# The first head's masked matrix made block by block while G is evacuated, in an SSD layer of a four-layer image network

## The edit

`turn_inputs(0)` and the scaling of head 0 are placed ahead of G. G goes through three PSUM slots (banks 0 to 5) instead of four, and the two slots for transposed inputs are banks 6-7 for even heads and 4-5 for odd ones. For head 0 the product E * GT is made by DVE in six parts between the evacuations: the first three blocks after block 3, then one block after each further evacuation, and the last at the end, each signalled on a new semaphore `m_parts`. `outputs(0)` waits for the whole of G to be evacuated and for the parts as it comes to them. The later heads keep their order.

```diff
+                def scale_inputs(n):
+
+                    j = n // ND
+                    dve.wait_ge(xt_ps, b * HEADS + (n + 1))
+                    if n >= 2:
+                        dve.wait_ge(y3_ready, b * HEADS + (n - 1))
+                    v.tensor_tensor(XT[:, n % 2, :].rearrange("p (s q) -> p s q", s=SB),
+                                    banks(6 - 2 * (n % 2)).rearrange("p (s q) -> p s q", s=SB),
+                                    DTS[:, j * SB:(j + 1) * SB].unsqueeze(2).to_broadcast([128, SB, 128]),
+                                    ALU.mult).then_inc(xt_ready, 1)
+
+                def mask(first, last):
+
+                    at = slice(TRI[first], TRI[last + 1])
+                    dve.wait_ge(g_kept, b * SB + (last + 1))
+                    ins = v.tensor_tensor(EE[0][:, at], EE[0][:, at], GT[:, at], ALU.mult)
+                    ins.then_inc(m_parts, 1)
+
+                scale_inputs(0)
                 for s in range(SB):
                     dve.wait_ge(g_ready, b * SB + (s + 1))
-                    g, at = banks(2 * (s % 4)), TRI[s]
+                    g, at = banks(2 * (s % 3)), TRI[s]
                     ins = v.tensor_tensor(GT[:, at:at + 128], g[:, 128 * s:128 * s + 128], TRIM[:, :], ALU.mult)
                     if s < SB - 1:
                         ins = v.tensor_copy(GT[:, at + 128:TRI[s + 1]], g[:, 128 * s + 128:T])
                     ins.then_inc(g_kept, 1)
+                    if s == 3:
+                        dve.wait_ge(e_ready, b * HEADS + 1)
+                        mask(0, 2)
+                    elif s > 3:
+                        mask(s - 1, s - 1)
+                mask(SB - 1, SB - 1)
...
-                for n in range(HEADS):
...
+                for n in range(1, HEADS):
+                    scale_inputs(n)
                     dve.wait_ge(e_ready, b * HEADS + (n + 1))
                     v.tensor_tensor(EE[n % 3], EE[n % 3], GT, ALU.mult).then_inc(m_ready, 1)
-                    if n >= 1:
-                        collect(n - 1)
+                    collect(n - 1)
                 collect(HEADS - 1)
...
+                def turn_inputs(n):
+
+                    j, k = n // ND, n % ND
+                    if n >= 2:
+                        pe.wait_ge(xt_ready, b * HEADS + (n - 1))
+                    elif n == 1:
+                        pe.wait_ge(g_kept, b * SB + 6)
...
+                        ins = nc.tensor.transpose(banks(6 - 2 * (n % 2))[:, 128 * s:128 * s + 128],
+                                                  x[:, 128 * s:128 * s + 128], IDENT[:, :])
+                    ins.then_inc(xt_ps, 1)
+
+                turn_inputs(0)
                 for s in range(SB):
-                    if s >= 4:
-
-                        pe.wait_ge(g_kept, b * SB + (s - 3))
+                    if s >= 3:
+
+                        pe.wait_ge(g_kept, b * SB + (s - 2))
...
+                def outputs(n):
+
+                    if n == 0:
                         pe.wait_ge(g_kept, b * SB + SB)
...
-                    pe.wait_ge(m_ready, b * HEADS + (n + 1))
+                    else:
+                        pe.wait_ge(m_ready, b * (HEADS - 1) + n)
...
+                            if n == 0:
+                                pe.wait_ge(m_parts, b * (SB - 2) + max(s - 1, 1))
...
-                for n in range(HEADS):
+                for n in range(1, HEADS):
                     turn_inputs(n)
-                    if n >= 1:
-                        outputs(n - 1)
+                    outputs(n - 1)
                 outputs(HEADS - 1)
```

More of the change, by code:

```diff
@@ L292, in build @@
         m_ready = sem("m_ready")
+        m_parts = sem("m_parts")
         y3_ready = sem("y3_ready")
@@ L1176, in _ @@
                 stage_end(pe, b, 5)
+                def turn_inputs(n):
[4 more added lines that the diff above has]
+                        pe.wait_ge(g_kept, b * SB + 6)
+                    if k:
+                        pe.wait_ge(xj_ready, b * (HD * 3) + (3 * j + k))
+                    x = XJ[:, k - 1, :] if k else XC[:, j, :]
+                    for s in range(SB):
+                        ins = nc.tensor.transpose(banks(6 - 2 * (n % 2))[:, 128 * s:128 * s + 128],
+                                                  x[:, 128 * s:128 * s + 128], IDENT[:, :])
+                    ins.then_inc(xt_ps, 1)
+                turn_inputs(0)
                 for s in range(SB):
-                    if s >= 4:
-                        pe.wait_ge(g_kept, b * SB + (s - 3))
+                    if s >= 3:
+                        pe.wait_ge(g_kept, b * SB + (s - 2))
                     for h in range(2):
@@ L1186, in _ @@
                         for c in range(2):
-                            ins = mm(PS[:, 2 * (s % 4) + h, lo - HALF * h:HALF], BCAT[:, c, 128 * s:128 * s + 128],
+                            ins = mm(PS[:, 2 * (s % 3) + h, lo - HALF * h:HALF], BCAT[:, c, 128 * s:128 * s + 128],
                                      CCAT[:, c, lo:hi], c == 0, c == 1)
                     ins.then_inc(g_ready, 1)
[L1190 to L1195, removed]
-                        pe.wait_ge(g_kept, b * SB + SB)
[L1197 to L1205, removed]
-                    pe.wait_ge(m_ready, b * HEADS + (n + 1))
+                def outputs(n):
+                    if n == 0:
+                        pe.wait_ge(g_kept, b * SB + SB)
+                    else:
+                        pe.wait_ge(m_ready, b * (HEADS - 1) + n)
                     pe.wait_ge(xt_ready, b * HEADS + (n + 1))
```

## The program it belongs to

```python
Lmat = jnp.exp(_segsum(Ac))
Y_diag = jnp.einsum('bclhn,bcshn,bhcls,bcshp->bclhp', Ch, Bh, Lmat, Xc)
...
out_y = _ssd(Xh * dts_full[..., None], dts_full * As[None, None, :], Bg, Cg, CHUNK)
out_y = out_y + Ds[None, None, :, None] * Xh
```

## Where the time went without the edit

| what | value |
| --- | --- |
| time, median of 3 runs | 4563.8 us (4550.32 to 4563.87) |
| the profiled execution | 4553.3 us, its span 4551.5 us |
| PE busy | 3616.4 us (79%) |
| DVE busy | 3295.0 us (72%) |
| ACT busy | 2912.2 us (64%) |
| POOL busy | 2829.5 us (62%) |
| mean granted PE clock | 0.933 |

### Profiler output for the unedited kernel

The page is one execution under the profiler, slowest core; times in us unless marked ns, Lnnn a source line. Parts: engine busy times, 40 slices in busy tenths (PEclk is TensorE's granted clock), DMA queues, the critical chain, the costliest instruction groups (busy, mean ns, idle before and its releaser), DMA issues.

```text
span 4551.5 us, 30487 instructions
## 1 busy us (share of the span) xinstructions
PE 3616.4 (79%) x8480; PEld 1520.2 (33%) x8480; DVE 3295.0 (72%) x2124; ACT 2912.2 (64%) x2043; POOL 2829.5 (62%) x1405
## 2 busy tenths in 40 slices
PE   4888888889488888888948888888884888888888
PEld 1333333344133333334413333333441333333344
DVE  6888876176788887617678888761767888876275
ACT  5999963053599996305359999630536999963053
POOL 4999984120499998412049999841204999984120
PEclk7999999899699999989969999998996999998899
DMA  1222230000122223000012222200001222220000
GB/s 49 88 91 86 92 94 0 1 0 2 47 88 93 92 87 91 0 1 0 5 45 88 93 93 90 88 0 1 0 7 43 88 92 93 93 85 0 1 0 7
DMA packets 63262, 229.17 MB, mean 50 GB/s; under 512 B 8660, under 2 KB 9480, under 8 KB 61544
## 3 DMA queue, kind: packets, MB, share of 16 engines
q1 hardware_dynamic: 63080, 227.04, 14.9%
HBM read 223.34 MB, written 3.67 MB: 50 GB/s over the span
## 4 chain that ended last, share of the span: by engine, by line
PE 36%; POOL 35%; issue 14%; DVE 11%; ACT 2%; DMA 1%; POOLq 1%; DVEq 0%; SPq 0%
PE PS L983 35%; POOL ARENA L429 26%; POOL ARENA L412 9%; DVE ARENA L767 2%; DVE PS L721 2%; DMA STREAM<-in_x 1%; PE PS L1201 1%; DVE ARENA L755 1%; DVE ST L692 1%; DVE ARENA L954 1%; DVE ARENA L758 1%; DVE ARENA L911 0%; DVE ARENA L721 0%; DVE PS L719 0%; DVE ARENA L708 0%
## 5 line engine op out<-in xcount | busy, mean ns | idle before, releaser
L983 PE MATMUL PS<-ARENA,IDENT 128*128 128x512 f32 x3872 | 1807.8, 608 | 578.1 <-DVE ARENA L790 300.7
L790 DVE TENSOR_TENSOR_SCAN ARENA<-PS,ARENA 128x1024 f32<-128x1024 f32 x768 | 1750.2, 2285 | 223.9 <-POOL ARENA L429 211.4
L429 POOL TENSOR_TENSOR ARENA<-ARENA 128x1024 f32<-128x1024 f32 x768 | 1793.8, 2395 | 65.0 <-ACT ARENA L574 46.0
L983 PE MATMUL PS<-ARENA 128*128 128x512 f32 (+6 forms) x3312 | 1368.4, 574 | 106.2 <-DVE ARENA L954 27.8
L983 PEld LDWEIGHTS PS<-ARENA,IDENT 128*128 128x128 f32 x3872 | 695.8, 190 | 1690.7 <-issue 680.1
L983 PEld LDWEIGHTS PS<-ARENA 128*128 128x128 f32 (+4 forms) x3312 | 598.7, 186 | 863.9 <-issue 739.0
L585 ACT ACTIVATE ARENA<-ARENA,GCOL,A 128x2048 f32<-128x2048 f32 x384 | 784.0, 2088 | 19.4 <-DVE ARENA L767 17.0
L392 POOL TENSOR_TENSOR ARENA<-ARENA 96x1024 f32<-96x1024 f32 (+1 forms) x136 | 324.3, 2385 | 441.7 <-ACT ARENA L514 431.0
L574 ACT ACTIVATE ARENA<-ARENA 128x1024 f32<-128x1024 f32 x192 | 385.9, 2010 | 0.0
L661 ACT ACTIVATE ARENA<-ARENA,A 128x4608 f32<-128x4608 f32 x48 | 197.7, 4135 | 176.4 <-PE PS L983 176.1
L566 ACT ACTIVATE PS<-STREAM,A 128x1024 f32<-128x1024 f32 x192 | 214.3, 1116 | 135.2 <-DVE ARENA L790 122.5
(11 more groups left out here) (135 smaller groups left out, 2472.6 us busy)
## 6 DMA issues: line engine op xcount, KB each, us to landing
ARENA<-bc_rows SPq DMA_DIRECT2D x288, 512.0 KB, 4.5
STREAM<-bc_rows SPq DMA_DIRECT2D x96, 512.0 KB, 3.5
STREAM<-in_x SPq DMA_DIRECT2D x8, 768.0 KB, 5.8
ARENA<-in_w SPq DMA_DIRECT2D x8, 576.0 KB, 8.8
ARENA<-in_ke SPq DMA_DIRECT2D x4, 1008.0 KB, 13.3
out_x<-STREAM SPq DMA_DIRECT2D x4, 768.0 KB, 4.3
ARENA<-in_wout SPq DMA_DIRECT2D x8, 288.0 KB, 10.4
ARENA<-in_win SPq DMA_DIRECT2D x4, 480.0 KB, 14.5
```

The source lines that it names most:

```text
L429: nc.gpsimd.tensor_tensor(slot, slot, by, ALU.mult).then_inc(drive_ready, 1)
L790: v.tensor_tensor_scan(w, a, w, 0.0, ALU.mult, ALU.add).then_inc(h_ready, 1)
L983: return nc.tensor.matmul(to, w, x, start=start, stop=stop)
```

## Expected

VectorE was taken as the limit before the first product, with TensorE waiting; 4.7 us from an earlier start plus 2.5 us of clock gave about 7.2 us an image, 29 us in four: 4535 us, 8 in 10 between 4520 and 4549.

## Measured

Change in run time: -0.86%.

The changed kernel took 4519.15 us (median of 4 runs, 4517.13 to 4522.01), the kernel before beside it 4560.01 us: a ratio of 0.9914, 95% interval 0.9895 to 0.9933. Timed once more on another occasion it took 4518.06 us against 4552.52 us, a ratio of 0.9925 (0.9905 to 0.9946). It is faster by 34 to 41 us.

What follows compares the result with a forecast made beforehand.

Steps and rivals of the forecast that it cites:

- The total: Whole kernel: about 7.2 us an image saved, 29 us in four images, giving a predicted 4535 us.
- The start of the first product: Third image, head 0: product starts near 3261.7 instead of 3266.4, once the last G block is kept; 4.7 us saved.
- The clock: First product: TensorE gaps of about 1 us each keep the clock up; 7.9 instead of 10.4, 2.5 us more saved.
- Three slots: Making of G: the three PSUM slots delay only the last G block, which is short.
- TensorE sets the pace from head 1 on: Later heads, after the first product: TensorE sets the pace as before the change.
- What the account left out: Head 0's masking: 6.58 us for the whole matrix before, about 4.9 us in parts between the evacuations.
- The slow end: New gaps drop the clock, whole first product at half speed: 10 us more an image, about 4585 us; slower: chance 0.02.
- The low end of the range: Kernel time: 4520 us, lower edge of the range 4520 to 4549 given 8 chances in 10.

## Review

### Why the prediction was right, and where its size was off

The main cause of the gain: VectorE's 6.58 us mask (the product E * GT) of the first head's whole matrix, for which TensorE stood idle 6.94 us, was spread between evacuations, and together with the inputs made ahead this let the first product start 5.0 us earlier and at full clock (7.99 us instead of 10.39). That is 7.4 us an image, and 30 of the 34 to 41 us measured. Where the rest comes from stays open in part (see "The total").

**The start of the first product.** The forecast was 4.7 us earlier; 5.0 were measured. Counted from the stage's first TensorE instruction, G was fully kept 3.7 us later (22.32 instead of 18.58 us: 1.0 us for eight transposes ahead, 2.7 us because masks stand between evacuations), but what lay between that and the product, namely transposes, scaling and mask, fell from 8.97 to 0.24 us. Neither half does it alone. With masks block by block but the inputs turned and scaled after G, the product started 2.7 us earlier than before the change; with the inputs ahead but one whole mask, also 2.7 us.

**The clock.** The forecast was 2.5 us, since gaps of about 1 us would not let it fall. No row on record showed how long a gap may be, so that was a guess, and it came true: 2.4 us were measured, with gaps of 0.64, 0.63 and 0.68 us and a granted clock of 1.00 instead of about 0.53 over the product's first half. That this is the clock, and not what runs beside the product, was shown in the kernel before: seven matmuls put into TensorE's wait, nothing else, left the start where it was and brought the product from 10.39 to 8.02 us. Waits of 3.74 us (masks block by block, inputs late) and 4.67 us (inputs ahead, one whole mask) still cost it: the product took 9.70 and 10.25 us. So the halves, at 3.4 and 2.9 us an image, add up to 6.2, and the whole change gives 7.4: only the whole closes the wait far enough. The Trainium skill, page "TensorE: Matmul & The Clock Gate", section "What's actually happening", says that the throttled clock is the default state and activity releases it; this case agrees, with 0.53 after an idle 6.94 us and 1.00 after gaps under 0.7 us.

**Three slots.** The forecast said that they delay only the last, short block of G. It was held up by 0.64 us in the changed kernel, and not at all in the kernel before with three slots alone, where the time did not change (ratio 1.0003, 0.9994 to 1.0013).

**TensorE sets the pace from head 1 on.** It held: 8.62 us a head in both. In the third image VectorE finished the second head's mask at 3250.12 (3245.18 + 4.94), and TensorE began the product that reads it at 3250.90, right behind the next transposes. Only 0.8 us of slack is left, so by these rows a first product earlier by more than that would have met VectorE's mask of the second head as the next limit.

**What the account left out.** The forecast has the whole mask at 6.58 us and its parts together at about 4.9, and does not say where the difference comes from. About 1.6 us of the 6.58 was lost to POOL's copy of the next inputs, which had started 0.14 us before the mask: the same mask took 4.96 us where it started first. In the changed kernel the loss falls on the last two masks (2.24 us together, where the 128x512 one took 0.68), beside the first product, whose later blocks alone need them.

**The slow end.** The forecast's way of being slower, the whole first product at half speed, was priced at 10 us more an image. The rows do not give that: 7.91 us at full clock would be about 15.8 at half, an estimate, and so 5.4 more than the 10.39 of before, hardly more than the 4.7 us saved. It did not happen.

**The total.** The step "about 7.2 us an image, 29 us in four" held: 7.4 us an image, 30.2 in stage 6, of which the next stage took 1.5 back, which is 28.7. The step that was off is the one from there to the kernel's time, where all other stages were put at no change and the kernel before at the median of its first three runs. That median was 4563.8 us; 27 and 13 later runs of the same kernel had medians of 4552.46 and 4552.52. And gains of 34.5 and 40.9 us were measured, not 28.7: in the first profile 7.4 us lie in stages that the change does not touch. These stages took from 3863.5 to 3872.4 us over eight profiles, longer where TensorE's mean clock was lower (0.933 before, 0.935 after the change); whether the change has a part in that stays open. The low end of the range, 4520 us, allowed too little for it: 4519.15 lies just below it.

### What to carry to other kernels

When one engine's long pass over a whole tile stands between another engine's last write and its next read, cut the pass along the blocks in which its input arrives, and move small preparations (here 1.2 us of scaling) ahead as well: each half alone left TensorE a wait of 3.7 us or more, and the product still lost clock. Price a TensorE wait as the wait plus what the next matmuls lose in clock, here 6.9 plus 2.4 us, and test the second part alone by filling the wait with matmuls that nobody reads. Check the slack of the next limit before expecting more, and judge a gain of under 1% by the stage's length in the trace, since the other stages wander by several microseconds with TensorE's clock.

### What the runs showed of the hardware that was not expected

Between VectorE and POOL the order of start decides who pays. With POOL's 128x1024 copy first by 0.14 us, it took 1.90 us and VectorE's mask 6.58; with the mask first by 0.60 us, the mask took 4.96 us and the copy 6.16. The Trainium skill, page "SBUF — State Buffer", section "Who interferes with whom", says that a VectorE instruction with two SBUF inputs contends with a GpSimd instruction that reads SBUF, and "Issue order, not op shape, decides who blocks"; these two runs agree: whichever started second took longer, by 1.6 and 4.3 us.

One f32 matmul is two records in the trace: 7 matmuls of 128x512 show as 14 records and took 6.17 us at full clock, so 0.88 us each. So the product of a head, 24 records in the rows and called 24 matmuls above, is 12 matmuls in the code. And 14 matmuls, meant to fill 6.0 us of TensorE's wait, took 12.18.

Stages with the same instructions differ in length with TensorE's granted clock. In one profile of the kernel before, the second stage of the four images took 40.2 us at a clock of 1.00, 41.7 and 41.5 at 0.96 and 42.5 at 0.92.
